# A weight ring of four half-size slots in place of two, in a linear-attention and mixture-of-experts layer

## What was changed

The ring has four slots of 2048 elements per partition in place of two of 4096, so it takes the same memory, and each slot has its own semaphore. Every slab is half as large: 256 columns (or rows, in the token projections) in place of 512, and 128 columns in place of 256 for the down weights. `ring_done` is called once for each of the smaller slabs, at the places where it stood before. The matmuls and their order stay as they are.

```diff
-NRING = 2
+NRING = 4
...
-        ring_sems = [(_sWA, sWA), (_sWB, sWB)]
+        ring_sems = [(_sWA, sWA), (_sWB, sWB), (_sWC, sWC), (_sWD, sWD)]
...
-        ring = [AL(f"ring{i}", [128, 4096], BF16) for i in range(NRING)]
+        ring = [AL(f"ring{i}", [128, 2048], BF16) for i in range(NRING)]
...
         def window_proj_tok(win, xb, whbm, dst, phi_scale):
-            slabs = [ring_load(whbm[q * 512:(q + 1) * 512, :]
-                               .rearrange("(k p) f -> p k f", p=128)) for q in range(2)]
+            slabs = [ring_load(whbm[q * 256:(q + 1) * 256, :]
+                               .rearrange("(k p) f -> p k f", p=128)) for q in range(4)]
...
-                    te.wait_ge(slabs[0][1][0], slabs[0][1][1])
-                    te.wait_ge(slabs[1][1][0], slabs[1][1][1])
+                    for q in range(4):
+                        te.wait_ge(slabs[q][1][0], slabs[q][1][1])
...
-            ring_done()
-            ring_done()
+            for _ in range(4):
+                ring_done()
...
-            for q in range(4):
-                gsl = ring_load(wg_hbm[:, q * 512:(q + 1) * 512]
+            for q in range(8):
+                gsl = ring_load(wg_hbm[:, q * 256:(q + 1) * 256]
                                 .rearrange("(k p) i -> p k i", p=128))
-                usl = ring_load(wu_hbm[:, q * 512:(q + 1) * 512]
+                usl = ring_load(wu_hbm[:, q * 256:(q + 1) * 256]
                                 .rearrange("(k p) i -> p k i", p=128))
-                for ii in range(4):
-                    i_t = 4 * q + ii
+                for ii in range(2):
+                    i_t = 2 * q + ii
...
-            for q in range(4):
-                dsl = ring_load(wd_hbm[:, q * 256:(q + 1) * 256]
+            for q in range(8):
+                dsl = ring_load(wd_hbm[:, q * 128:(q + 1) * 128]
                                 .rearrange("(k p) o -> p k o", p=128))
-                for oo in range(2):
-                    o_t = 2 * q + oo
+                for oo in range(1):
+                    o_t = q
```

More of the change, by code:

```diff
@@ L132, in build_program @@
         nc.semaphore("sWB") as _sWB,
+        nc.semaphore("sWC") as _sWC,
+        nc.semaphore("sWD") as _sWD,
         nc.semaphore("sX") as _sX,
@@ L139, in build_program @@
     ):
-        sW, sWA, sWB, sX, sT, sO = (
-            Ctr(x) for x in (_sW, _sWA, _sWB, _sX, _sT, _sO))
-        ring_sems = [(_sWA, sWA), (_sWB, sWB)]
+        sW, sWA, sWB, sWC, sWD, sX, sT, sO = (
+            Ctr(x) for x in (_sW, _sWA, _sWB, _sWC, _sWD, _sX, _sT, _sO))
+        ring_sems = [(_sWA, sWA), (_sWB, sWB), (_sWC, sWC), (_sWD, sWD)]
         ve.set_fence(_sV)
@@ L343, in window_proj_feat @@
         def window_proj_feat(win, xb, whbm, dst, phi_scale):
-            slabs = [ring_load(whbm[:, q * 512:(q + 1) * 512]
-                               .rearrange("(k p) f -> p k f", p=128)) for q in range(2)]
+            slabs = [ring_load(whbm[:, q * 256:(q + 1) * 256]
+                               .rearrange("(k p) f -> p k f", p=128)) for q in range(4)]
             for grp, ft in enumerate(range(8)):
-                slot, wld = slabs[ft // 4]
+                slot, wld = slabs[ft // 2]
                 bk = grp % 4
@@ L353, in window_proj_feat @@
                     te.matmul(psv,
-                              slot[:, k * 512 + (ft % 4) * 128:k * 512 + (ft % 4) * 128 + 128],
+                              slot[:, k * 256 + (ft % 2) * 128:k * 256 + (ft % 2) * 128 + 128],
                               xb[:, k * T + win * W:k * T + (win + 1) * W],
@@ L378, in window_proj_tok @@
                     for k in range(8):
-                        slot = slabs[k // 4][0]
-                        kin = k % 4
+                        slot = slabs[k // 2][0]
+                        kin = k % 2
                         te.matmul(psv,
@@ L571, in build_program @@
                         qtw=qtw, ktw=ktw, ytw=ytw)
-            slabs = [ring_load(WOT[:, q * 512:(q + 1) * 512]
-                               .rearrange("(k p) f -> p k f", p=128)) for q in range(2)]
+            slabs = [ring_load(WOT[:, q * 256:(q + 1) * 256]
+                               .rearrange("(k p) f -> p k f", p=128)) for q in range(4)]
             te.wait_ge(_sV, cb.get("banks", 0))
             for grp, o in enumerate(range(8)):
-                slot, wld = slabs[o // 4]
+                slot, wld = slabs[o // 2]
                 bk = grp % 4
@@ L582, in build_program @@
                     te.matmul(psv,
-                              slot[:, k * 512 + (o % 4) * 128:k * 512 + (o % 4) * 128 + 128],
+                              slot[:, k * 256 + (o % 2) * 128:k * 256 + (o % 2) * 128 + 128],
                               ytw[:, k * W:(k + 1) * W],
@@ L726, in expert @@
                             te.matmul(PSA[:, tc * 512:(tc + 1) * 512],
-                                      gsl[0][:, k * 512 + ii * 128:k * 512 + ii * 128 + 128],
+                                      gsl[0][:, k * 256 + ii * 128:k * 256 + ii * 128 + 128],
                                       XB[:, k * T + tc * 512:k * T + (tc + 1) * 512],
@@ L738, in expert @@
                             te.matmul(PSB[:, tc * 512:(tc + 1) * 512],
-                                      usl[0][:, k * 512 + ii * 128:k * 512 + ii * 128 + 128],
+                                      usl[0][:, k * 256 + ii * 128:k * 256 + ii * 128 + 128],
                                       XB[:, k * T + tc * 512:k * T + (tc + 1) * 512],
@@ L791, in expert @@
                             te.matmul(PSA[:, tc * 512:(tc + 1) * 512],
-                                      dsl[0][:, ki * 256 + oo * 128:ki * 256 + oo * 128 + 128],
+                                      dsl[0][:, ki * 128:ki * 128 + 128],
                                       HT[:, ki * T + tc * 512:ki * T + (tc + 1) * 512],
```

## What the kernel has to compute

```python
x = layernorm(x + attn(x))   # gated linear attention: 16 heads of 64, elu+1 features
x = layernorm(x + ffn(x))

def expert(x, Wg, Wu, Wd):
    return silu(x @ Wg.T) * (x @ Wu.T) @ Wd.T     # Wg, Wu: 2048 x 1024, Wd: 1024 x 2048

def ffn(x):
    out = expert(x, Wg_s, Wu_s, Wd_s)
    probs = sigmoid(x @ Wr.T + rb); scores, idx = top_k(probs, 2)
    cw = (one_hot(idx, 8) * scores[..., None]).sum(-2)
    for e in range(8):
        out = out + cw[..., e:e + 1] * expert(x, Wg[e], Wu[e], Wd[e])
    return out
```

## The kernel as it stood

| | |
|---|---|
| time, median of 2 runs | 5458.59 us (5310.49 to 5606.7) |
| profiled execution, its own time | 5294.62 us |
| span of the profile (slowest core) | 5293.0 us |
| spans of the 8 cores | 5266.1 to 5293.0 us |
| busy: PE, DVE, ACT | 3796.7, 1556.7, 571.9 us |
| chain that ended last | PE 70%, DMA 11%, DVE 10%, issue 4% |
| expert stage | from about 1900 to 5200 us |
| its DVE products: silu by up, then by the routing weight | 688 and 426 ns each |
| weight slab as it lands on chip | 1024 KB |

### Profiler output for the unedited kernel

The page is one execution under the profiler, slowest core; times in us unless marked ns, Lnnn a source line. Parts: engine busy times, 40 slices in busy tenths (PEclk is TensorE's granted clock), DMA queues, the critical chain, the costliest instruction groups (busy, mean ns, idle before and its releaser), DMA issues.

```text
span 5293.0 us, 52448 instructions; the slowest of 8 cores (5266.1 to 5293.0 us)
## 1 busy us (share of the span) xinstructions
PE 3796.7 (72%) x18591; PEld 1750.1 (33%) x18912; DVE 1556.7 (29%) x2457; ACT 571.9 (11%) x938; POOL 157.0 (3%) x179
## 2 busy tenths in 40 slices
PE   1444353534327889889899899899898898898871
PEld 0222222222115334334344344344343343343330
DVE  0343525253541112222222222222212222222233
ACT  0112020201010100100100101101101101101101
POOL 0000000000000000000000000000000000000000
PEclk8776675756556999999999999999999999999985
DMA  7332131413100221222122222231221132222211
GB/s 145 61 51 48 33 64 17 80 17 64 17 0 1 32 37 28 33 40 40 31 34 32 32 32 33 32 40 24 33 40 30 29 46 32 32 32 32 33 16 64
DMA packets 198467, 200.86 MB, mean 38 GB/s; under 512 B 5541, under 2 KB 177702, under 8 KB 196166
## 3 DMA queue, kind: packets, MB, share of 16 engines
q0 software_dynamic: 194416, 180.43, 22.3%
q1 hardware_dynamic: 3798, 17.04, 0.9%
HBM read 369.43 MB, written 8.39 MB: 71 GB/s over the span
## 4 chain that ended last, share of the span: by engine, by line
PE 70%; DMA 11%; DVE 10%; issue 4%; another core or an unknown queue 2%; ACT 1%; DVEq 0%; POOL 0%; ACTq 0%; POOLq 0%
PE PS L81 70%; DMA ring<-WGE 4%; DMA ring<-WVT 2%; DVE SCR L81 2%; DVE R L81 2%; DMA ring<-WKT 2%; DVE vt_s L81 1%; DMA ring<-WDE 1%; DMA ring<-WUE 1%; DVE Ssb L81 1%; DVE XPQKY L81 1%; DVE ach_s L81 1%; ACT rq_s L81 1%; DVE XB L81 1%
## 5 line engine op out<-in xcount | busy, mean ns | idle before, releaser
L81 PE MATMUL PS<-XB,ring 128*128 128x512 bf16 x9533 | 2170.9, 388 | 348.8 <-DMA ring<-WGE 228.7
L81 PEld LDWEIGHTS PS<-XB,ring 128*128 128x128 bf16 x9728 | 966.2, 100 | 1553.0 <-issue 460.6
L81 PE MATMUL PS<-HT,ring 128*128 128x512 bf16 x4516 | 1008.8, 384 | 99.6 <-DMA ring<-WDE 84.2
L81 DVE TENSOR_TENSOR HT<-sg_s,PS 128x512 bf16<-128x512 bf16 x576 | 396.4, 688 | 1638.9 <-PE PS L81 1635.8
L81 PEld LDWEIGHTS PS<-HT,ring 128*128 128x128 bf16 x4608 | 454.5, 99 | 653.9 <-issue 122.7
L81 ACT ACTIVATE sg_s<-PS 128x512 bf16<-128x512 f32 x576 | 344.0, 597 | 2958.2 <-PE PS L81 2808.9
L81 DVE TENSOR_TENSOR R<-R,PS 128x512 f32<-128x512 f32 x320 | 220.2, 688 | 951.2 <-PE PS L81 951.2
L81 DVE TENSOR_TENSOR HT<-HT,cwbc 128x512 bf16<-128x512 bf16 x512 | 217.9, 426 | 54.7 <-DVE HT L81 1.8
L81 PE MATMUL PS<-ring,XB 128*128 128x512 bf16 x500 | 129.6, 422 | 112.9 <-DMA ring<-WKT 55.9
L81 PE MATMUL PS<-XB,onesb 128*128 128x512 bf16 x62 | 36.3, 585 | 202.3 <-ACT rq_s L81 202.3
L81 PE MATMUL PS<-ring,XPQKY 128*128 128x512 bf16 x500 | 126.1, 415 | 71.4 <-DMA ring<-WVT 65.3
(11 more groups left out here) (92 smaller groups left out, 1278.8 us busy)
## 6 DMA issues: line engine op xcount, KB each, us to landing
ring<-WGE POOLq DMA_DIRECT2D x32, 1024.0 KB, 8.5
ring<-WUE POOLq DMA_DIRECT2D x32, 1024.0 KB, 12.8
ring<-WDE POOLq DMA_DIRECT2D x32, 1024.0 KB, 9.5
ring<-WKT POOLq DMA_DIRECT2D x24, 1024.0 KB, 12.1
ring<-WVT POOLq DMA_DIRECT2D x16, 1024.0 KB, 11.4
R<-XT SPq DMA_DIRECT2D x1, 8192.0 KB
ring<-WQT POOLq DMA_DIRECT2D x8, 1024.0 KB, 11.5
ring<-WOT POOLq DMA_DIRECT2D x8, 1024.0 KB, 11.1
```

The lines of the kernel that those rows point to most:

```text
L81: last = getattr(eng, meth)(*a, **k)
```

## A guess before measuring

TensorE was taken to set the expert stage's time, except where it waits for weights. Savings of 351 + 90 us less 12 us of new cost made 429 us off the profiled 5295 us: about 4866 us, range 4800 to 4990.

## Timing with the edit

The edit saved 8.4% of the run time.

| | before | after |
|---|---|---|
| median of all runs | 5359.62 us (5291.48 to 5606.7) | 4897.69 us (4850.39 to 5455.99) |
| ratio to before | 1 | 0.9165, 95% interval 0.9117 to 0.9213 |
| profiled execution, its own time | 5294.62 us | 4875.56 us |
| span of core 2 in that execution | 5293.0 us | 4848.2 us |
| first cast of layer norm 1 starts (core 2) | 1406.5 us | 1385.3 us |

The medians of all runs hold some in which the cores of one die had a lower clock; the ratio leaves those out, and the fastest runs, 5291 and 4850 us, stand in the same ratio. The page after is that of core 5. 423.9 of them fall between the two layer norms, which is the expert stage with what surrounds it.

What follows compares the result with a forecast made beforehand.

Steps and rivals of the forecast that it cites:

- expert waits for weights: Expert stage: TensorE's waits on WGE, WDE, WGS and WDS, 36 in all, would vanish, saving 351 us.
- low clock after them: Expert stage: the granted clock is low after each weight wait, losing 2.5 us; without 36 waits, 90 us saved.
- new wait for the last product: Before each down stage: last products, formerly hidden behind the weight wait, now show, 1.3 us nine times, costing 12 us.
- attention: Attention projections: waits stay; token projections may lose 1 us per extra issue, feature projections gain as much: zero.
- The loads fit under the matmuls: Experts: a pair lands within 12.8 us under 27 us of matmuls, a down slab within 9.5 under 13.6 us.
- Twice as many packets do no harm: Weight loads: half down slabs keep their packet count at half length; landing stays covered, and transfers do not slow TensorE.
- Unbroken work might be granted a lower clock: Expert stage: clock 0.83 instead of 1.00 adds 580 us to 2850 us of matmuls, ending near 5450 us; slower: chance 0.03.

## Review

### Why the prediction was right

The main cause: in the nine experts TensorE no longer stands still 36 times while a gate/up pair (one slab of each of the two matrices) or the first down slab is loaded. With four half slots the next pair, or the first two down slabs, land under the matmuls of the present pair. The changed kernel takes 0.9165 of the old time (interval 0.9117 to 0.9213). With only those 36 waits put back into it, it takes 0.9788: 333.4 of the 444.8 us won on core 2 are lost again.

The 444.8 us between the spans of core 2, against the 429 us that the prediction had summed:

| term | predicted | measured | from |
|---|---|---|---|
| expert waits for weights | 351 us | 360.4 us | the waits of both traces; 9.0 us for the up weights had been left out |
| low clock after them | 90 us | 79 us | what is left over, 2.2 us a wait |
| new wait for the last product | -12 us | -16.0 us | the waits after, 9 times 1.8 us |
| attention | 0 us | 21.2 us | start of layer norm, 1406.5 and 1385.3 us |

The sum came within 16 us, and partly by luck: 11 us too much for the clock and 4 too little for the new wait stood against 9 us of waits and 21 us of attention that were put at nothing.

- **The loads fit under the matmuls: right.** The prediction set 12.8 us for a pair to land against 27 us of matmuls, and 9.5 against 13.6 us for a down slab. Measured, a pair of half slabs has landed about 8.5 us after its first issue (up weights 7.6 us after theirs, 0.9 us later), and its matmuls take 27.6 us; a half down slab lands in 6.5 us (median, 9.3 the longest) against 13.8 us of matmuls. Not one wait for expert weights is left.
- **Twice as many packets do no harm: right.** The packets of gate and up slabs became half as long and took 64 in place of 104 ns, more than half. The queue's share of the DMA engines rose from 22.3% to 29.5%, which is room that the kernel had. The Trainium skill, "DMA: Bandwidth & Descriptors", section "Bandwidth", advises batching transfers to 1 MiB or more. The landings here agree that halves are less efficient: a gate slab of 1024 KB as it lands took 8.5 us, one of 512 KB 5.9 us. But DMA throughput didn't set the end; the order of loads and matmuls did, as the 36 waits put back show with the transfers unchanged.
- **Smaller slabs are not the gain: shown.** With half slabs and no pair ahead the kernel took 5527.26 us at its fastest, against 5290.06 us for the kernel before. There were 72 waits of 6.9 us in place of 36 of about 9.6 us (core 7).
- **A wait costs a second time through the clock: right, a little too large.** The prediction had 2.5 us each, from one place. The two traces leave 2.2 us, and so does the kernel with the 36 waits put back. Filling the old kernel's waits with useless matmuls, so that only the idleness went, made it 85.6 us faster on core 2, with a ratio of 0.9841 (0.9816 to 0.9866); 81.8 us of that lie between the layer norms, 2.3 us each. In the trace the granted clock was 0.64 in the ten microseconds behind a wait, and 1.00 when the wait had been filled. The Trainium skill, "TensorE: Matmul & The Clock Gate", section "What's actually happening", says that the array drops to 1.2 GHz when idle and returns to 2.4 GHz once busy. The trace agrees: behind the wait one matmul's weight load follows the last by 0.43 us, behind the filled one by 0.21 us (46 in 9.62).
- **Unbroken work might be granted a lower clock: it was not.** This was the prediction's strongest way to a slower kernel, at a clock of 0.83. The granted clock was 1.00 over 2981 us of the expert stage, where before had 0.95 with the waits in it. The threat was sized a little small: the experts' matmuls take about 2990 us at full pace (nine times 221.17 us of gate/up and 110.67 us of down), not 2850, so 0.83 would have cost some 610 us and not 580.
- **Attention was forecast to give nothing: a small miss.** The step that failed was that the extra issues of the token projections (WVT, in part WKT) cost what the feature projections (WQT, in part WKT) gain. The waits for WKT and WQT fell from 95.8 + 29.0 to 86.7 + 22.0 us, 16 us, while those for WVT, which need all four slabs, went from 121.0 to 122.7 us. The gain as a whole is real: on core 2 layer norm 1 started at 1406.5 and 1403.0 us in the two kernels with whole slabs, and at 1385.3 and 1384.2 us in the changed kernel and in the one with the 36 waits put back. But single executions scatter: against before, cores 0, 1 and 3 of the changed kernel started it 18 to 20 us earlier, cores 4 and 5 started it 9 and 11 us later. Nothing was run that changes only one kind of projection, so how the 21 us divide between them stays open.

### What to carry to other kernels

Count the slots of a ring against when they come free, not against the memory: two slots that are used and released as a pair are no double buffer. Cutting the slabs in half, so that two pairs fit into the same memory, turned each exposed load into a hidden one, while halving them without loading ahead made the kernel slower. When a wait of TensorE is priced, add what the low clock takes from the matmuls behind it, here 2.2 to 2.5 us on waits of 7 to 10 us each.

### What the runs showed of the hardware

- Extra matmuls made a kernel faster: 36 x 42 of them, 332 us of TensorE work in waits, took the place of idleness and made it 85.6 us faster on core 2 (ratio 0.9841).
- A transfer of half the bytes in as many packets took 5.9 us to land against 8.5 us (gate weights), so a wait for it fell by under a third (9.6 to 6.9 us). Packets of 512 bytes took 64 ns against 104 ns for 1024 bytes, and 42 ns for 256 bytes against 63 ns for 512 bytes in the kernel before.
